# Which engine makes the rotary tables of a sandwich kernel: GpSimd or VectorE

## The edit

The eight operations leave POOL's stream and go into DVE's, in the same form: four after `st` and ahead of the wait for y, two after `yy`, one between the first tile's residual and its norm, one ahead of the second tile's norm.

```diff
@@ gpsimd, mixer
-        pool.wait_ge(scale_dma, 16 * 3)
-        for t in range(TILES):
-            for kind in range(4):
-                nc.gpsimd.tensor_tensor(wts["tab"][:, :, t, kind, :],
-                                        scales_in[:, kind // 2, :].rearrange("p (l d) -> p l d", l=DEPTH),
-                                        rope_in[:, :].rearrange("p (t k d) -> p t k d", t=TILES, k=4)[:, t, kind, :]
-                                        .unsqueeze(1).broadcast_to([P, DEPTH, DH]), ALU.mult)
@@ vector, mixer
             ins.then_inc(s_done, 1)
+        def rotary_table(t, kind):
+            nc.vector.tensor_tensor(wts["tab"][:, :, t, kind, :],
+                                    scales_in[:, kind // 2, :].rearrange("p (l d) -> p l d", l=DEPTH),
+                                    rope_in[:, :].rearrange("p (t k d) -> p t k d", t=TILES, k=4)[:, t, kind, :]
+                                    .unsqueeze(1).broadcast_to([P, DEPTH, DH]), ALU.mult)
+
+        dve.wait_ge(scale_dma, 16 * 3)
+        for kind in range(4):
+            rotary_table(0, kind)
         dve.wait_ge(y_mm, 1)
 ...
         nc.vector.tensor_tensor(yy[:, :, :], yy[:, :, :], zs[:, :, :], ALU.mult).then_inc(y_steps, 1)
+        rotary_table(1, 0)
+        rotary_table(1, 1)
 ...
         statistics(1, 1, out_bank[1][:, 0:DIM])
         residual(0)
+        rotary_table(1, 2)
         normalise(0)
         residual(1)
         dve.wait_ge(xsT_mm, 1)
         nc.vector.tensor_copy(xs[0:DH, 0, tile(0)], xs_bank[0][0:DH, 0:P])
+        rotary_table(1, 3)
         normalise(1)
```

## What the kernel has to compute

```python
# mixer (Mamba2): x (8, 256, 128), one sequence for each core
proj = x @ W_in.T                      # z, xBC, dt
xBC = silu(conv(xBC)); dt = softplus(dt_raw + dt_bias)
y = ssd_scan(x_ssm, dt, A, B, C) + x_ssm * D_skip
y = (y * silu(z)) @ W_out.T
...
# each of the 6 attention layers that follow rotates q and k:
q = l2norm(q) * q_scale;  k = l2norm(k) * k_scale
q = q * cos * scale + rotate_half(q) * sin * scale
k = k * cos / scale + rotate_half(k) * sin / scale
```

## Where the time went without the edit

| what | value |
|---|---|
| time, median of 2 runs | 283.5 us (282.52 to 284.49) |
| the profiled execution: its own time | 284.44 us |
| its span, the slowest core's (core 7) | 282.7 us |
| spans of cores 0 to 6 | 281.7, 279.0, 278.4, 280.7, 279.4, 279.9, 276.3 us |
| busy over the span, core 7 | PE 87%, DVE 69%, ACT 69%, POOL 56% |
| first DVE instruction of the layers starts | core 7: 32.44 us; core 0: 29.81 us |
| DVE's waits for ACT's `rstd` in the second norm, core 7 | 0.60 us (tile 0), 0.43 us (tile 1) |

### Its profile

The page is one execution under the profiler, slowest core; times in us unless marked ns, Lnnn a source line. Parts: engine busy times, 40 slices in busy tenths (PEclk is TensorE's granted clock), DMA queues, the critical chain, the costliest instruction groups (busy, mean ns, idle before and its releaser), DMA issues. The chain is left out here.

```text
span 282.7 us, 10544 instructions; the slowest of 8 cores (276.3 to 282.7 us)
## 1 busy us (share of the span) xinstructions
PE 246.8 (87%) x4304; PEld 177.9 (63%) x4304; DVE 196.1 (69%) x386; ACT 195.2 (69%) x403; POOL 157.4 (56%) x179
## 2 busy tenths in 40 slices
PE   7949567998999798899989989899899989997752
PEld 3726214667867666667677667676786666766641
DVE  2795592876958658858869679587696894876224
ACT  3761545679688379497796895977968749578261
POOL 5680378585594293593755947747659266372000
PEclk9997799999999799999999999999999999999976
DMA  6993004626414117125154162431420602003000
GB/s 138 206 294 116 0 0 108 179 77 112 119 54 138 57 42 173 60 66 146 43 132 132 39 149 62 104 94 38 119 56 8 149 3 49 14 2 78 2 0 19
DMA packets 13998, 23.86 MB, mean 84 GB/s; under 512 B 2176, under 2 KB 6144, under 8 KB 13952
## 3 DMA queue, kind: packets, MB, share of 16 engines
q1 hardware_dynamic: 13808, 23.13, 31.8%
q10 hardware_dynamic: 144, 0.07, 0.1%
HBM read 17.47 MB, written 0.13 MB: 62 GB/s over the span
## 5 line engine op out<-in xcount | busy, mean ns | idle before, releaser
L789 POOL TENSOR_TENSOR qk<-qk 128x512 f32<-128x512 f32 x48 | 61.5, 1281 | 34.5 <-DVE qk L1232 34.5
L1232 DVE TENSOR_TENSOR qk<-psum,tab 128x1024 f32<-128x1024 f32 x48 | 58.6, 1220 | 5.7 <-ACT sqr L1076 5.3
L812 POOL TENSOR_TENSOR qk<-qk,rn 128x512 f32<-128x512 f32 x48 | 49.1, 1043 | 10.5 <-ACT rn L1087 8.8
L149 ACT ACT_TABLE_LOAD x30 | 38.5, 1283 | 1.9 <-PEq L1489 1.2
L782 POOL TENSOR_TENSOR wl<-wraw,wh 128x512 fp32r<-128x512 f32 x20 | 25.6, 1281 | 24.0 <-ACT wh L1061 24.0
L1133 ACT COPY oT<-psum 128x512 f32<-128x512 f32 x24 | 14.1, 587 | 26.3 <-PE psum L876 25.8
L1239 DVE TENSOR_REDUCE ss<-sqr 128x8 f32<-128x512 f32 x48 | 31.5, 676 | 0.0
L1076 ACT ACTIVATE sqr<-psum 128x512 f32<-128x512 f32 x48 | 28.5, 593 | 4.3 <-PE psum L853 2.4
L876 PE MATMUL psum<-first,qk 128*128 128x128 f32 x192 | 26.2, 276 | 1.6 <-POOL qk L812 1.4
L865 PE MATMUL psum<-wv,xs 128*64 128x512 f32 x96 | 25.9, 617 | 1.2 <-DVE qk L1232 1.2
L1246 DVE TENSOR_REDUCE mx<-psum 128x8 f32<-128x512 f32 x24 | 16.6, 691 | 13.8 <-PE psum L909 13.5
(11 more groups left out here) (154 smaller groups left out, 499.8 us busy)
## 6 DMA issues: line engine op xcount, KB each, us to landing
wraw<-in_w_qk SPq DMA_DIRECT2D x24, 256.0 KB, 3.5
v_even<-v_odd SPq DMA_DIRECT2D x36, 130.0 KB, 2.4
wv<-in_w_v SPq DMA_DIRECT2D x12, 256.0 KB, 2.8
wo<-in_w_o SPq DMA_DIRECT2D x12, 256.0 KB, 3.3
w<-in_w SPq DMA_DIRECT2D x12, 170.5 KB, 3.0
w<-in_w SPq DMA_DIRECT2D x6, 192.0 KB, 3.2
v_even<-v_odd SPq DMA_DIRECT2D x12, 65.0 KB, 2.0
rope_in<-in_rope SPq DMA_DIRECT2D x1, 256.0 KB, 6.0
```

Of the source, the lines that this page charges most:

```text
L149: act.add_instruction(mybir.InstLoadActFuncSet(name=nc.get_next_instruction_name(), act_func_set_id=table_set, ins=[], outs=[]))
L789: nc.gpsimd.tensor_tensor(c, c, s[:, :, ::-1, :], ALU.add).then_inc(rope_added[k], 1)
L812: nc.gpsimd.tensor_tensor(h, h, w, ALU.mult).then_inc(qk_done[k], 1)
L1232: nc.vector.tensor_tensor(qk[:, k, :, :].rearrange("p w (h d) -> p w h d", d=DH), src, table, ALU.mult).then_inc(roped[k], 1)
```

## On the chip

The edit saved 1.1% of the run time.

| | before | after |
|---|---|---|
| median | 283.92 us (13 runs) | 280.1 us (14 runs) |
| lowest to highest | 282.21 to 286.86 us | 279.25 to 282.43 us |
| ratio after/before, 95% interval | | 0.9893 [0.9864, 0.9922] |
| slowest and fastest core, profiled execution | 282.7, 276.3 us | 277.4, 274.2 us |
| `st`, first start to last end, cores 0 to 7 | 3.91, 3.93, 3.17, 3.93, 3.91, 3.94, 3.94, 6.12 us | 1.40 or 1.41 us on all |

A forecast was written before the change was run, and what follows sets the result against it. The mixer's chain over DVE, TensorE and ACT bounds. Core 0: yy 1.0 us earlier, minus 0.35 and 0.2, leaves 0.5 us; the slowest of eight gains about 1 us, giving 282.4 us, range 280.8 to 283.8.

The forecast's parts named there:

- What bounds: First 32 us, the mixer: one dependent chain over DVE, TensorE and ACT sets the end; layers behind, some 250 us, untouched.
- Held off by POOL: st beside POOL's tables: 128x256 operations average 2835 ns against 485 ns; freed, st takes 1.64 us instead of 3.91 on core 0.
- Verdict and direction: Whole kernel: 282.4 us, from 280.8 to 283.8 in 8 cases of 10; within 2% has a chance of 0.96.
- the work added on DVE: Tables at 0.56 us each: four, 2.3 us, between st and yy; yy 1.0 us earlier, core 0 gains 0.5 us.
- The last four tables: After yy: two, 1.15 us, in a wait of 0.80 us; two in the norms' waits; costs 0.35 and 0.2 us.
- the other cores look like core 0: st on the cores other than the slowest: taken to last as on core 0, 3.91 us, against 6.12 us on the slowest.
- The slowest core: It gains 3.4 us or a little more; core 0, 1.0 us behind, becomes slowest; slowest of eight gains about 1 us.
- The rival: DVE's tables, with broadcast operand and strided output, take 0.9 us each, nothing hidden, kernel 285 us; no separate chance given.

## Afterwards

### Why the prediction was right about the mechanism and too small in its sum

The main cause of the measured outcome is that POOL's eight table operations held DVE off. While they ran, the four operations that make `st` took 3.2 to 6.1 us instead of 1.41, and on seven of the eight cores the three taps of the convolution ahead of them 2.2 to 3.5 us instead of 1.53. Of the 2.70 us by which the layers began earlier on average, 0.65 arose ahead of `st`, 2.00 between the start of `st` and that of `yy`, and 0.05 behind it. It is shown from two sides. With POOL's tables left where they were and only one operand of `st` put in PSUM, `st` took 1.39 us on every core, `yy` started at 18.98 us on average as in the changed kernel, though the taps were still held on six cores, and the kernel took 0.9917 [0.9876, 0.9959] of the time before. With POOL's eight operations added again to the changed kernel, for a result that nobody reads, `st` took 3.6 to 4.3 us again and the kernel 1.0039 [1.0005, 1.0073].

Point by point:

- **What bounds.** The prediction named one chain over DVE, TensorE and ACT in the mixer and left the layers alone. Right: the layers began 2.70 us earlier on average, against 3.0 us (2.2 to 3.9) by the ratio.
- **Held off by POOL.** It read the 2835 ns of a 128x256 operation, beside 485 ns of the same form, as DVE being held off. Right, by the two kernels just named. The Trainium skill, "SBUF — State Buffer", section "Who interferes with whom", states that a DVE instruction with two SBUF inputs contends with a GpSimd instruction that reads SBUF, and that one with at most one SBUF input outside the 2-port modes does not. The traces agree: 2835 ns for `st`, and 557 ns for `gm`, one of whose inputs is in PSUM, with POOL running and without.
- **Verdict and direction.** A gain, within 2%: right. The size was wrong: 282.4 us, from 280.8 to 283.8, was said, and 280.1 us measured, outside the range on the fast side.
- **The first step that failed: the work added on DVE, which made core 0's gain 0.5 us.** It was 1.74. Durations were added up: 1.64 us for `st` and 2.3 us for four tables, 3.94 together. On core 0 the four tables followed the start of `st` after 1.32 us and took 1.92 us, 3.24 together, as each of these starts 0.08 us before the one ahead of it has ended. So from `st` to `yy` core 0 saved 1.69 us instead of 1.0, and `st` itself started 0.10 us earlier. The last four tables were put at 0.35 and 0.2 us. From `yy` to the layers core 0 took 9.07 us where it had taken 9.02: 0.05 us. Leaving out all eight tables moved the start of the layers by 0.13 us only. The first four were hidden because TensorE began y 1.74 us after `st` had begun, behind six filler products (multiplications of zeros that keep it busy), and DVE would have waited for y anyway; in a kernel without tables in which `st` came later than those products, `yy` followed `st` after 2.50 us instead of 3.23.
- **The second step that failed: "the other cores look like core 0".** The cores entered the layers earlier by 1.74, 1.90, 2.75, 3.48, 2.39, 2.99, 2.03 and 4.31 us (cores 0 to 7). Five of the other seven had `st` held as long as core 0 (3.91 to 3.94 us), but cores 2 to 5 had started it 0.7 to 1.9 us later than core 0, on cores 2, 3 and 5 with taps that had lost 1.3 to 2.0 us where core 0's lost 0.65. The prediction had no term for the taps; it had read them on the one core on which they met no table. On cores 3 and 7 TensorE's granted clock fell to its lower level behind its waits for `st`. On core 3 `yy` came 5.67 us after `st`, where core 0 took 4.93 with the same `st`; on core 7 DVE waited 1.67 us for the output product instead of 0.80. So the hold was followed by a slower TensorE on two cores. That the waits bring the clock down is not shown: core 0 waited 0.88 and 1.18 us and kept its clock.
- **The slowest core.** The prediction took 3.4 us or more for core 7 (4.31 measured), and 1 us for the slowest of eight, because core 0, 1.0 us behind it, would then be the slowest. Neither comes out of its own terms: 6.12 us of `st` and core 7's wait of 1.23 us, less 3.94, are 3.4 us, but 0.55 us for the last four tables still had to go off; and a core that was 1.0 us behind and gains 0.5 leaves the slowest 1.5 us lower. Above all, one execution's order of cores was taken for a property of the kernel. In 31 executions of the kernel before, each of the eight cores was the slowest at least once, core 7 in two. The 3.0 us measured are near the 2.70 us by which the average core entered the layers earlier.
- **The rival**, tables at 0.9 us each with nothing hidden: they last 0.55 us, in spite of the broadcast operand and the strided output, and are hidden almost wholly.

### What to carry to other kernels

Before work is called free because its engine idles, look at what the neighbour does meanwhile: compare the same operation of the same shape inside and outside of that stretch, and on every core, since the overlap shifts by a microsecond from core to core and one core can miss it by chance. When GpSimd and VectorE must overlap on a chain that counts, one operand of VectorE's operation in PSUM was enough here (3.9 us down to 1.39 for `st`). Work put into an engine's wait should be priced by the distance from start to start in a row of such operations, not by the duration of one, and by what ends the wait: here TensorE's filler products, which left room for four tables. And before a prediction rests on which core is slowest, look at several executions.

### What the runs showed of the hardware

- An operation that is held lasts until one of POOL's operations is over, and not always the next one. On cores 0, 1 and 3 to 6 the four `st` operations took 3.91 to 3.94 us together; after the first each lasted 1.1 to 1.2 us, about one POOL table of 1.0 to 1.2 us. On core 7 a single one lasted 5.20 us and so let all the remaining tables pass, though it had started at 15.36 us, in the middle of them:

```profile
15.36 5.20 DVE L524 SCALAR_TENSOR_TENSOR st<-dec,sp,gm 128x256 f32<-128x256 f32 x1
```

  What decides between the two is open; it was not tried.
- A memset on POOL, which reads nothing, held a cast of 128x4 on DVE from SBUF to SBUF: the cast took 1.38 us where it met the memset alone, and 2.99 us where it had started 0.3 us ahead of it, during another operation of POOL; without the memset it takes 0.17 us. The same page and section of the Trainium skill say that copies and casts can run in a 2-port mode and then contend with GpSimd. The trace agrees in the hold, for a cast as small as four columns; it doesn't show the mode.
- The number of SBUF inputs is not the whole of it: a scale of 128x128 from SBUF to SBUF, with one tensor input, took 0.76 us beside POOL's tables and 0.35 without, while statistics of the same 128x128 input took 0.29 us in both.
- Some of the hold is left in the changed kernel. Ahead of the taps, a DVE operation of 128x4 with two SBUF inputs took 1.15 us on cores 5 and 6, beside three casts and a subtraction of 128x128 on POOL, and 0.16 us on core 0, where it came after the last of them. Nothing was run to say what that costs.
- POOL loses little in this: on core 0 eight tables took 7.97 us where neither the taps nor `st` competed, and 8.55 us where both did. DVE lost 2.5 us in `st` and 0.65 in the taps on the same core.
